# Attention of 16 batches: keys and queries projected per four batches and spread through scratch memory, for projections per batch turned by matmuls

## What was changed

Both attention phases are rewritten. One matmul of 512 columns projects k, or q, for four batches, with the weight columns permuted on the host so that features come out on partitions in the order head-in-quad, feature, quad. In attention 1 a second matmul with turned weights gives the rotated partner, and rope becomes two multiplications of 128x512 on DVE and a sum on POOL. The high and low parts are stored to scratch in device memory (three copies for each of k and q), and fetched from there into `kexp`, `q1`, `kd` and `q2exp` for a pair of batches at a time. The row maxima are transposed separately (`negative`) and put into two rows of `q2exp` by a DMA. The operands for a pair are twice as large, and their clearing is done in the setup for attention 0 and at the start of the phase for attention 1. The loops are unrolled. The four expert projections of the last phase are loaded at the start of routing 1; the first large weights are loaded at steps 4, 6 and 8 of attention 0.

```diff
-def zero_pads(pool, k, done):
...
+    k.scratch = [[nc.dram_tensor(f"{o}_rows{n}", (G, 2, 3, 128, 2, S), F32).ap() for o in "kq"] for n in range(2)]
...
-    k.load_at = dict(zip((0, 1, 2, 3, B - 4, B - 3, B - 2), [small] + one_each))
+    k.load_at = dict(zip((4, 6, 8), [small] + one_each))
...
+            clear_pads(None, pool, k, cleared)
...
+    k.kexp = [sb(f"kexp{m}", [128, PER, QUADS, 2, S], F32R) for m in range(2)]
+    k.q2exp = [sb(f"q2exp{m}", [128, PER, QUADS, 2, S], F32R) for m in range(2)]
+    k.kd = [sb(f"kd{m}", [128, QUADS, 2, S], F32R) for m in range(2)]
+    k.q1 = [sb(f"q1{m}", [128, QUADS, 2, S], F32R) for m in range(2)]
...
+def clear_pads(dve, pool, k, done):
+    if pool is not None:
+        for m in range(2):
+            pool.memset(r2(k.q1[m][:]), 0.0).then_inc(done[1], 1)
+            pool.memset(k.vaug[m][:], 0.0).then_inc(done[1], 1)
+            pool.wait_ge(done[1], 4 * m + 2)
+            pool.memset(k.vaug[m][:, :, :, HD], 1.0).then_inc(done[1], 1)
+            pool.memset(r2(k.q2exp[m][:]), 0.0).then_inc(done[1], 1)
+    if dve is not None:
+        for m in range(2):
+            dve.memset(r2(k.kexp[m][:]), 0.0).then_inc(done[0], 1)
+        ones_in_kd(dve, k, done[0])
+def ones_in_kd(dve, k, done):
+    for m in range(2):
+        whole = k.kd[m][:].rearrange("p a b s -> p (a b s)")
+        dve.tensor_copy(whole, k.ones_rows[:].broadcast_to([128, QUADS * 2 * S])).then_inc(done, 1)
+CLEARED = (4, 8)
...
-    def steps(eng, step):
...
+    def order(norm=nothing, project=nothing, turn_x=nothing, values=nothing, scores=nothing, mix=nothing, probs=nothing,
+              heads=nothing, turn_o=nothing, minus=nothing, negative=nothing, out=nothing):
+        norm(0)
+        project(0, 0)
+        turn_x(0)
+        project(0, 1)
+        values(0)
+        norm(1)
+        project(1, 0)
+        for b in range(B + 2):
+            t, s = b - 2, b - 1
+            on = lambda i: 0 <= i < B
+            if on(b):
+                scores(b, (0, 1))
+            if on(t):
+                mix(t)
+            if on(b):
+                scores(b, (2, 3))
+            if on(s):
+                probs(s, (0, 1))
+            if on(t):
+                heads(t)
+            if on(s):
+                probs(s, (2, 3))
+            if on(t):
+                turn_o(t)
+            if on(b):
+                minus(b)
+            g, part = (b + 5) // GT, (b + 5) % GT
+            if 1 <= g < G:
+                if part == 0:
+                    norm(g)
+                    project(g, 0)
+                if part == 1:
+                    turn_x(g)
+                    project(g, 1)
+                if part == 2:
+                    values(g)
+            if on(b):
+                negative(b)
+            if on(t):
+                out(t)
+            def load_ctx(g):
+                after(sp, vp_r, g - 1)
+                sp.dma_start(k.ctxg[g % 2][:], a["ctxT"][:, g * GW:(g + 1) * GW]).then_inc(ctx_in[g % 2], 16)
+            def send(g, o):
+                high, low = k.halves[2 * o:2 * o + 2]
+                sp.wait_ge(h_r[o], g + 1)
+                sp.wait_ge(l_r[o], g + 1)
+                for slot, src in enumerate((high, low, high) if o == 0 else (high, high, low)):
+                    sp.dma_start(scr[n][o][g, :, slot].rearrange("a p b s -> p a b s"),
+                                 r2(src[:]).rearrange("p (a b) s -> p a b s", b=2)).then_inc(sent_r[o], 16)
+            def fetch(p, o, dst, wide, done):
+                g = 2 * p // GT
+                sp.wait_ge(sent_r[o], STORES * (g + 1))
+                rows = scr[n][o][g, p % 2].rearrange("s (j c) b t -> j s (c b t)", j=PER)
                 for j in range(PER):
+                    at = slice(SLOTS * j, SLOTS * j + 3 * HD)
+                    sp.dma_start(r2(dst[at, j] if wide else dst[at]).rearrange("p q b s -> p (q b s)"),
+                                 rows[j].rearrange("s (d w) -> s d w", d=HD)).then_inc(done, 16)
+            def for_scores(p):
+                after(sp, s_r, 2 * QUADS * (p - 1))
+                if n:
+                    sp.wait_ge(cleared[0], CLEARED[0])
+                    sp.wait_ge(cleared[1], CLEARED[1])
+                fetch(p, 0, k.kexp[p % 2], True, kexp_in[p % 2])
+                fetch(p, 1, k.q1[p % 2], False, q1_in[p % 2])
+            def for_probs(p):
+                after(sp, st_r, 2 * QUADS * (p - 1))
+                fetch(p, 0, k.kd[p % 2], False, kd_in[p % 2])
+                fetch(p, 1, k.q2exp[p % 2], True, q2_in[p % 2])
+            def negative(b):
+                sp.wait_ge(nc_r, b + 1)
+                at = k.q2exp[b // 2 % 2][NEGMAX:NEGMAX + 2, :, :, b % 2, :]
+                sp.dma_start(r2(at).rearrange("p j q s -> p (j q) s"), k.negr[b % 2][:]).then_inc(neg_in[b % 2], 16)
+            load_ctx(0)
+            load_ctx(1)
+            send(0, 0)
+            send(0, 1)
+            for_scores(0)
+            for_probs(0)
+            for b in range(B + 1):
+                if n == 0:
                     for dst, src, done in k.load_at.get(b, ()):
                         sp.dma_start(dst, src).then_inc(done, 16)
+                g, part = (b + 5) // GT, (b + 5) % GT
+                if part == 3 and 2 <= g + 1 < G:
+                    load_ctx(g + 1)
+                if part == 1 and 1 <= g < G:
+                    send(g, 0)
+                if part == 2 and 1 <= g < G:
+                    send(g, 1)
+                if b % 2 == 0 and b + 2 < B:
+                    for_scores(b // 2 + 1)
+                if b % 2 == 1 and b + 1 < B:
+                    for_probs(b // 2 + 1)
+                if b < B:
+                    negative(b)
...
+            def norm(g):
+                pool.wait_ge(mv_r, GT * (g + 1))
+                after(pool, xn_r, GT * g)
...
+            def project(g, o):
+                if not rope:
+                    return
+                (t1, t2) = k.spun
+                pool.wait_ge(spin2_r[o], g + 1)
+                pool.tensor_tensor(t1[:], t1[:], t2[:], ALU.add).then_inc(spun_r[o], 1)
+                pool.wait_ge(h_r[o], g + 1)
+                pool.tensor_tensor(k.halves[2 * o + 1][:], t1[:], r2(k.halves[2 * o][:]), ALU.subtract).then_inc(l_r[o], 1)
...
+            def project(g, o):
+                after(act, sent_r[o], STORES * g)
+                if rope:
+                    act.wait_ge(spun_r[o], g + 1)
+                    act.activation(k.halves[2 * o][:], k.spun[0][:], ACT.Copy).then_inc(h_r[o], 1)
+                else:
+                    act.wait_ge(pr_r[o], g + 1)
+                    act.activation(k.halves[2 * o][:], split3(PR[:]), ACT.Copy).then_inc(h_r[o], 1)
...
+            def project(g, o):
+                if rope:
+                    for first, ready, by, table, done in ((0, pr_r, bias, 0, spin1_r), (1, pr2_r, bturn, 1, spin2_r)):
+                        dve.wait_ge(ready[o], g + 1)
+                        if o:
+                            dve.wait_ge(l_r[0], g + 1)
+                        else:
+                            after(dve, l_r[1], g)
+                        dve.scalar_tensor_tensor(k.spun[first][:], split3(PR[:]), by[o][:],
+                                                 k.rope[:, table:table + 1, :].broadcast_to([128, GT, S]),
+                                                 ALU.add, ALU.mult).then_inc(done[o], 1)
+                else:
+                    dve.wait_ge(h_r[o], g + 1)
+                    dve.tensor_tensor(k.halves[2 * o + 1][:], split3(PR[:]), r2(k.halves[2 * o][:]), ALU.subtract)\
+                       .then_inc(l_r[o], 1)
+                if o == 0:
+                    dve.wait_ge(rstd_r, g + 1)
+                    after(dve, x_tr, g)
+                    for t in range(GT):
+                        dve.tensor_scalar(k.xg[:, t, :], k.x[:, g * GT + t, :], k.mv4[:, t, 0:1], k.rstd4[:, t:t + 1],
+                                          ALU.subtract, ALU.mult).then_inc(xn_r, 1)
...
+            def minus(b):
+                whole = k.negm[:, b % 2].rearrange("p j q -> p (j q)")
+                dve.wait_ge(max_r, QUADS * (b + 1))
+                after(dve, ng_r, b)
+                dve.tensor_copy(k.negt[:, 0, :], whole).then_inc(hi_r, 1)
+                dve.wait_ge(hi_r, b + 1)
+                dve.tensor_tensor(k.negt[:, 1, :], whole, r2(k.negt[:, 0, :]), ALU.subtract).then_inc(lo_r, 1)
...
+            def project(g, o):
+                bank_free(pe, g, 2 * o)
+                if o:
+                    src = k.xTg
+                else:
+                    src = k.ctxg[g % 2]
+                    pe.wait_ge(ctx_in[g % 2], 16 * (g // 2 + 1))
+                pe.matmul(PR[:], wproj[o][:], src[:], start=True, stop=True).then_inc(pr_r[o], 1)
+                if rope:
+                    pe.wait_ge(spin1_r[o], g + 1)
+                    pe.matmul(PR[:], wturn[o][:], src[:], start=True, stop=True).then_inc(pr2_r[o], 1)
...
```

(212 more changed lines are left out.)

377 lines of the change are left out of this document (47 added, 330 removed).

## The computation

```
x = x + attention0(layernorm(x), ctx)    # causal, no bias on q, k, v
x = x + mixture0(layernorm(x))           # 8 experts, top 2
x = x + attention1(layernorm(x), ctx)    # not causal, biases, rope applied twice
x = x + mixture1(layernorm(x))           # 16 experts for q, k, v and o

attention: q, k, v = xn @ Wq.T, ctx @ Wk.T, ctx @ Wv.T      # 16 heads of 8 features
           w = softmax(q_h @ k_h.T / sqrt(8));  y = concat(w @ v_h) @ Wo.T + bo
```

## Baseline

| | before |
|---|---|
| median of 3 executions | 778.1 us (778.1 to 781.36) |
| profiled execution: its own time / its span | 779.61 us / 777.6 us |
| PE (matmul) busy | 607.9 us, 78% of the span |
| DVE / ACT / POOL busy | 434.5 / 367.1 / 411.6 us |
| mean granted TensorE clock | 0.875 of full |
| DMA traffic | 45.93 MB, 55941 packets |
| start of the context load of attention 1 / start of its last output projection (L586) | 326.98 us / 495.9 us |
| start of the first output projection of attention 0 | 50.4 us |

### One profiled run, no edit

How to read it: one execution, slowest core, us unless ns; L and a number is a source line. 1 busy time by engine, 2 the same in 40 slices (tenths; PEclk the granted TensorE clock), 3 DMA queues, 4 the chain that set the end, 5 groups by cost and what they waited for, 6 DMA issues and landing times. The chain is left out here.

```text
span 777.6 us, 12923 instructions
## 1 busy us (share of the span) xinstructions
PE 607.9 (78%) x3539; PEld 456.5 (59%) x3554; DVE 434.5 (56%) x1018; ACT 367.1 (47%) x766; POOL 411.6 (53%) x636
## 2 busy tenths in 40 slices
PE   1689899863599999768888888441599999999854
PEld 0466666631467877446666665241387878878642
DVE  2557676529534444366767675437363566566455
ACT  1256666533477777425656566511233344344421
POOL 2346666427257877654545452293364556566332
PEclk9889999965689999857979899655799999999977
DMA  3363234500000000012222222000643322320000
GB/s 85 78 201 95 73 78 133 172 15 1 0 1 0 2 0 0 7 34 59 72 57 71 64 66 55 11 0 2 195 136 95 109 73 66 120 78 31 1 14 14
DMA packets 55941, 45.93 MB, mean 59 GB/s; under 512 B 7296, under 2 KB 46224, under 8 KB 54992
## 3 DMA queue, kind: packets, MB, share of 16 engines
q1 hardware_dynamic: 55888, 45.30, 20.5%
HBM read 27.32 MB, written 1.18 MB: 37 GB/s over the span
## 5 line engine op out<-in xcount | busy, mean ns | idle before, releaser
L1087 POOL TENSOR_TENSOR z_low<-hw,z_high 128x512 fp32r<-128x512 f32 x64 | 82.2, 1295 | 86.1 <-ACT z_high L1169 81.1
L923 POOL TENSOR_TENSOR z_low<-hw,z_high 128x512 fp32r<-128x512 f32 x64 | 82.7, 1293 | 34.7 <-ACT z_high L961 32.8
L447 DVE TENSOR_REDUCE negm<-bank 128x4 f32<-128x512 f32 x128 | 82.4, 683 | 16.4 <-PE bank L519 15.4
L1169 ACT ACTIVATE z_high<-hw 128x512 fp32r<-128x512 f32 x64 | 40.1, 635 | 101.3 <-DVE hw L1121 98.7
L896 PE MATMUL bank<-z_high,proj_high 128*128 128x512 f32 x192 | 77.6, 404 | 12.4 <-POOL z_low L1087 9.6
L392 ACT ACTIVATE pt<-bank 128x512 f32<-128x512 f32 x128 | 69.8, 595 | 33.7 <-PE bank L526 33.4
L950 DVE TENSOR_TENSOR hw<-hs,bank 128x512 f32<-128x512 f32 x64 | 44.0, 688 | 64.6 <-POOL z_low L923 47.7
L897 PE MATMUL bank<-z_high,proj_low 128*128 128x512 f32 x192 | 76.9, 400 | 0.0
L1121 DVE TENSOR_TENSOR hw<-tT,wb 128x512 f32<-128x512 f32 x64 | 57.2, 919 | 33.5 <-POOL z_low L1087 19.3
L898 PE MATMUL bank<-z_low,proj_high 128*128 128x512 f32 x192 | 75.5, 393 | 0.0
L526 PE MATMUL bank<-q2exp,kd 128*128 128x512 f32 x128 | 56.0, 490 | 18.2 <-ACT pt L392 10.5
(11 more groups left out here) (205 smaller groups left out, 1424.4 us busy)
## 6 DMA issues: line engine op xcount, KB each, us to landing
wb<-wrows SPq DMA_DIRECT2D x64, 256.0 KB, 3.4
kexp<-kd SPq DMA_DIRECT2D x128, 64.0 KB, 2.1
q2exp<-q SPq DMA_DIRECT2D x128, 64.0 KB, 2.1
proj<-in_proj SPq DMA_DIRECT2D x3, 1024.0 KB, 5.3
ctxc<-in_ctxT SPq DMA_DIRECT2D x32, 64.0 KB, 2.0
ew<-in_ew SPq DMA_DIRECT2D x2, 1024.0 KB
x_res<-in_x SPq DMA_DIRECT2D x1, 1024.0 KB, 4.9
proj_o<-in_proj SPq DMA_DIRECT2D x1, 1024.0 KB, 5.8
```

The costliest lines, as they stand in the source:

```text
L447: dve.tensor_reduce(k.negm[:, par, PER * q:PER * q + PER], SC[q % 2][:].rearrange("p (h s) -> p h s", s=S), AX.X, ALU.max, negate=True).th ...
L923: eng.tensor_tensor(k.zl[v % Z][:], k.hw[v % 2][:], r2(k.zh[v % Z][:]), ALU.subtract).then_inc(low_r, 1)
L1087: pool.tensor_tensor(k.zl[v % Z][:], k.hw[v % 2][:], r2(k.zh[v % Z][:]), ALU.subtract).then_inc(low_r, 1)
```

## On the chip

Change in run time: +19.9%.

The changed kernel takes 935.34 us (median of four, 933.48 to 937.24) against 779.73 us for the kernel before: a ratio of 1.199, with a 95% interval of 1.194 to 1.204. The profiled execution has a span of 933.4 us and a mean granted TensorE clock of 0.809 (before 0.875).

The account below looks back on a forecast made before the run. TensorE was taken to come first, ahead of DVE and ACT. Sum: 778 - 35 (steps) + 15 + 4 (starts) + 13 (routing 1 load) - 5 (end of attention 0) = 770 us, range 742 to 802 us.

Parts of the forecast that it names:

- the gain of 35 us from 1.2 and 1.0 us a step: Attention steps: without turning matmuls, 16 steps gain 1.2 us each in attention 0 and 1 us each in attention 1.
- The other side: Attention steps: maxima's chain queues behind large fetches, TensorE waits, steps gain nothing, 805 us; chance of slower 0.36.
- The TensorE work that was to go: Attention steps: turning matmuls, 1.7 us of TensorE a batch, go; a small transpose and second projection in attention 1 come.
- 5 us forecast for taking large loads out of the end of attention 0: End of attention 0: freed of the loads for routing 1, it gains 5 us.
- The starts: 19 us forecast: Attention starts: clearing and four batches prepared before the first score cost about 15 us in attention 1, 4 in attention 0.
- Clearing: Start of attention 1: POOL clears 2 x 7168 elements per partition before the first norm, 12.6 us.
- Routing 1: 13 us forecast: Routing 1: waits for 4.2 MB, 12 to 21 us, which ACT rounds before copying for the router; 13 us more.

## Looking back

### Why the prediction was wrong

The main cause of the outcome, +155.6 us where -8 was forecast, is that the fetches from scratch run on three of the 16 DMA engines. Their DMA share is flat at 0.19, which is 3.0 of 16 engines, their rate is 79 GB/s, and the 786 thousand bytes of a batch take 10 us of it, in steps (one batch each) that used to last 8.3 to 9.0 us. With the rows of a fetch laid out at one stride, and the stores to scratch in the same order, the kernel took 833.9 us instead of 935.3 us: 101 us, about two thirds of the loss. In the traces 79 us of that came back in the steps and 23 us at the starts of the two phases. Of the whole loss 93 us lie in the steps and 67 us at the starts, with some 4 us gained elsewhere.

**The step that failed: the gain of 35 us from 1.2 and 1.0 us a step.** It weighed compute engines only. The 96 KB fetches, eight a batch, were never given a duration; the one DMA rate that was read, 198 GB/s at a share of 0.58, belongs to other transfer shapes. The steps became 3.6 us longer in attention 0 and 2.6 us longer in attention 1.

**The other side was named, with a price too low.** It was said that the maxima could queue behind the large fetches and that the gain would then be lost, at 805 us. That assumed that the step could not get longer than before. The queueing was there (9.6 us from issue to data for 16 KB), but most of it was a symptom: without that DMA at all (no maximum subtracted) the kernel still took 898.4 us, and with it issued by ACT on a queue of its own 925.2 us.

**The TensorE work that was to go did go, and paid only in some steps.** The stretches from first to last second pass, in attention 0 and attention 1 (length; busy time of PE, weight loads, DVE, ACT, POOL; granted clock; DMA share; GB/s), are shown for the kernel before, for the changed kernel, and for a kernel with two repairs: the fetches laid out at one stride, and the DMA of the maxima issued by ACT. That kernel took 826.4 us.

```profile
40.50:165.10 124.60, 109.78 (x978) 77.49 (x991) 76.44 (x195) 78.85 (x173) 68.98 (x154) 0.98 0.41 114
354.90:490.10 135.20, 114.46 (x936) 82.68 (x934) 89.31 (x260) 80.15 (x174) 59.59 (x158) 0.90 0.26 63
...
66.60:245.90 179.30, 112.32 (x798) 67.63 (x812) 61.61 (x156) 52.70 (x115) 42.18 (x67) 0.80 0.28 96
474.80:648.50 173.70, 114.06 (x764) 71.34 (x764) 65.58 (x163) 50.93 (x112) 15.20 (x14) 0.74 0.22 83
...
49.50:185.70 136.20, 99.84 (x812) 60.59 (x813) 65.26 (x159) 54.50 (x115) 42.48 (x68) 0.90 0.45 136
402.10:536.20 134.10, 95.47 (x764) 61.73 (x764) 64.11 (x162) 52.46 (x112) 15.16 (x14) 0.86 0.35 111
```

With the repairs TensorE is busy 10 and 19 us less than before, 29 us in all where 35 were forecast, although its granted clock is lower. In the changed kernel itself none of this shows: the clock fell from 0.98 and 0.90 to 0.80 and 0.74 while TensorE waited for operands, and fewer matmuls took as long as the old ones. What the lower clock cost of the loss is not separated by a run. In the repaired kernel a step without a projection takes 6.5 us in attention 1. In steps with the query projection, up to 14.8 us, TensorE waits for rope and for the copies behind it. This is why the repaired kernel gains only 1 us over the steps of attention 1.

**The order of the small loads was not in the forecast.** The 23 small loads for the later phases are now issued at step 4 of attention 0. They keep SyncE busy for 11.7 us (94.84 to 106.49 us), and the stores and fetches of the next group stand behind them: from one second pass to the next it was 21.8 us there, with 10.4 and 14.1 us beside it. The kernel before has 17 such loads and issues them by 31.3 us, ahead of its first second pass. With both repairs two steps there still took 12.4 and 14.7 us, and the steps of attention 0 came to 136.2 us against 124.6 us before. No run moves the loads alone. Of the 5 us forecast for taking large loads out of the end of attention 0 some 3 were there to gain: two steps at that place took 9.0 and 9.1 us before, where their neighbours took 7.4 to 7.6 us.

**The starts: 19 us forecast, 67 us measured in the changed kernel.** Clearing was sized well: 12.6 us for POOL in the sum. In the trace of the changed kernel both engines clear, and DVE is the later one (start, duration, engine, instruction):

```profile
406.99 3.47 DVE L212 MEMSET kexp<- 128x4096 f32 x1 [1.83 <-PEq L65]
...
411.26 3.47 DVE L212 MEMSET kexp<- 128x4096 f32 x1 [0.80 <-issue]
...
414.65 5.08 DVE L220 CAST kd<-ones_rows 128x1024 fp32r<-128x1024 f32 x2
...
419.65 0.85 DVE L501 BATCH_NORM_STATS2 stat<-x_res 128x6 f32<-128x128 f32 x4
...
438.99 2.96 SPq L367 DMA_DIRECT2D kexp<-k_rows  x4
...
451.71 1.19 PE L604 MATMUL bank<-kexp,q 128*128 128x512 f32 x2 [9.80 <-DMA q<-q_rows]
```

After the start at 406.06 us come 13.6 us until the first norm, 19.3 us for a group of four to be normalized, projected, turned by rope and stored, and 12.7 us for the first fetches: 45.7 us to the first score, where before it was 13.9 us. That is 31.8 us more, where 15 were forecast, nearly all for the clearing; the group's own serial time and the duration of the fetches were what it left out. From the first score to the first second pass another 9 us are lost (23.1 us, before 14.0). With both repairs attention 1 still needs 57.2 us to its first second pass, 29.3 us more than before, and attention 0 needs 9.0 us more. These two make 38 us of the 46 us between the two profiled spans that then remain; the steps of attention 0 make another 12 us, and some 4 us are gained elsewhere.

**Routing 1: 13 us forecast, 0 measured.** From the last residual of attention 1 to ACT's first rounding of weighted rows (`z_high`) in the last phase it is 56.1 us before and 56.0 us after. The load came out at the short end of the 12 to 21 us counted: ACT began its copies 12.2 us after SyncE began to issue it. But two powers on POOL (2.92 and 2.90 us) kept the router waiting before as well, so its first matmul came only 4.3 us later (21.6 us after the last residual, 17.3 before). And that was given back by something the forecast did not have: of the comparisons on DVE that normally take 0.42 us, two took over 4 us while POOL ran its large subtractions before (4.15 and 4.60 us), one after (4.14 us).

### What to carry to other kernels

Give each DMA on the critical path a duration from the shape of its two sides before you count what it saves on the compute engines, and put an outermost dimension with a large divisor there. A DMA share that is flat at a low value while an engine waits can mean a few full engines, not idle ones (here 0.19 was three). Count also what the issuing engine has in front of a transfer: 23 small loads in one place held up the fetches for 11.7 us. The wait that the page names shows who came last: take it away in a run, and see how much of it comes back as time (here, for the DMA of the maxima, 37 of 113 us) before you call it the cause.

### What the runs showed of the hardware

With the outermost dimension of the source at 3, fetches of 96 KB in 4 KB rows moved 78 to 79 GB/s at a DMA share of 0.19, for as long as they were alone. The same bytes in 1 KB pieces, at 24 rows to one stride, no longer held the share at 0.19 (it reached 0.41 over 5 us), though there are four times as many pieces. In issue they were a little slower: four took SyncE 3.16 us instead of 2.84 us. A 16 KB DMA issued with eight of the 4 KB-row fetches ahead of it in its queue landed after 9.6 us.

The packet records of the traces can be counted too. From 180 to 228 us the changed kernel has 889 packets of 4 KB (37 fetches of 24), 128 of 512 bytes (four DMAs of maxima) and 119 of 4 bytes. With the fetches at one stride, 150 to 168 us has 1869 packets of 1 KB (19 fetches of 96), 96 of 512 bytes (three DMAs of maxima) and 234 of 4 bytes. If each DMA ends with one 4-byte packet on every engine it uses, this fits 3 engines a fetch in the one and 12 in the other, and 2 for a DMA of maxima: 37 x 3 + 4 x 2 = 119, and 19 x 12 + 3 x 2 = 234.

While TensorE stood idle from 143.9 us on, its granted clock fell from 1.00 (up to 146 us) to 0.50 (from 147 us), so the matmuls after the wait began at the lower of its two levels.
